# Four output banks closed together by fp32 products on 32x64 parts of the array, V gathered from GpSimd, and a reordered setup

## The chip, the cores and the metric

The kernel runs on one core of a Trainium2 chip. The metric is the device time of one execution in microseconds (us), the median of the runs shown. One execution was also recorded by the hardware profiler; all rows below are of that one.

## The reference

The input `x` holds 64 sequences of 64 tokens by 512 features. Four layers follow each other, each with a residual, and each sequence picks its own small weights by an index: `e` (of 4), `f` (of 8), `g` (of 8) and a row of 200.

```python
x = x + _L0_cond_ref(...)   # x@W_base.T + scaling[e] * (((x@Wt.T)@A[e].T)@B_w[e].T)@Wp.T   (rank 16)
x = x + _L1_cond_ref(...)   # x@W.T + scalings[f] * ((x@A[f].T)@Bm[f].T)                    (rank 16)
x = x + _L2_cond_ref(...)   # einsum('bct,bcd->bdt', x, weights2[g])     mixes the 64 tokens
x = x + _L3_cond_ref(...)   # einsum('bct,bcd->bdt', x, weights3[cond])  mixes the 64 tokens
```

All is float32. The feature layers commute with the token layers, so the kernel first mixes tokens and then applies one 512x512 matrix and a rank-32 correction chosen by `e` and `f`.

## The kernel before

Two sequences make a *pair* (128 rows), four pairs a *quad*; there are 32 pairs and 8 quads. TensorE (PE) does, for each quad: the two token matrices multiplied (`token_mix`, into `p_ps`); the tokens mixed (`mix`, into `y_ps`, 64x64 parts of the array); the rank space (`z_ps`), the product of the mixed rows with U, 128x32 parts; and the output (`o_ps`), for each pair 12 products of 128x512 with the shared matrix `g01` and 2 with V. `g01` and the mixed rows are split into a high and a low part in float32r, so 3 products per 128 features stand for one float32 product. A float32 product that is not split is recorded as two matmul records.

**The turn.** A quad is worked in two halves (`half(i, h)`), each of two pairs: the rank products of these pairs, the token mixing of the two pairs after them, then `apply` for each of the two pairs: 12 products with `g01` and 2 with V. `o_ps` has two banks, one for each pair of a half. The first half of a quad also does the next quad's `token_mix`. Quads 1 to 6 are one hardware loop (L945); 0 and 7 are written out.

**V.** A row block of V (16 rows by 512 features, high and low part side by side) depends on `e` or `f`. SyncE (SP) fetches four blocks per pair with DMAs from `v_table` in HBM (`fetch_v`, L265), 16 per quad; ScalarE (ACT) copies the 64 high rows again to the lower partitions (`double_v`, L453). The rank result `z` is likewise split: `z_half`, `z_sum`, then `z` high on ACT and `z` low on VectorE (DVE), both on the path to the V products, which wait for `zl_set` and `v_twice` (L882, L883).

**Other engines in a turn.** DVE copies `y_ps` to `y_all` (`copy_y`), makes the low part (`low_y`), and at the end of a quad adds the identity to the fourth layer's matrices (`add_w3`) and copies eight chosen 64x64 matrices (`place_w2`, L659), which the next quad's first PE instruction waits for. ACT makes the high parts (`high_y`) and copies `o_ps` out. GpSimd (POOL) copies the chosen U blocks (`place_u`, 16 small copies per quad) and gathers the fourth layer's matrices with indirect DMAs (`gather_w3`, 4 per quad). SP also loads `x` and stores the output.

**Setup.** Before the first rank product, PE makes `g01` (96 products, in `g01_step(0..3)`), and the tables U and V: transposes of `Wp` (`wpT`), `a1T`, `a0T`, `w2T`, then `v0` (from `B_w` and `wpT`, 12 products), `v0T`, `v1`, `gu1T`, `cross`, `v0g1`, `u0T` (from `a0T` and `Wt`, 12 products), `gu1`, `u0`, `up_0..3`. `ORDER` (L185) gives each step a PSUM bank; PE waits in `free_bank` until both readers of the bank's last user are done. ACT and DVE read each result in the order of `ACT_STEPS` and `DVE_STEPS`. The setup loads go out on SP's queue in the order of the code (L230 to L244), and ACT's queue carries five small ones.

Of the kernel before, what the change touches and what calls it, by code (L numbers as in the profile page):

```python
# [37 lines left out]
def build(nc, x, e0_ids, e1_ids, e2_ids, e3_ids, w_base, w_t, a0, b0, w_p, s0, w1, a1, b1, s1, w2, w3, out):  # L38
# [9 lines left out]
    with ctx:  # L48
# [3 lines left out]
        def sem(name):  # L52
# [3 lines left out]
        v_table = nc.dram_tensor("v_table", [R0 + R1, 2 * D], F32, kind="Internal").ap()  # L56
# [73 lines left out]
        z = sb("z", [PART, 2, PART], F32R)  # L130
        z_half = sb("z_half", [ZR, 2, SEQ])
        z_sum = sb("z_sum", [ZR, 2, SEQ])
        y_all = [sb(f"y_all{n}", [PART, KC, PART]) for n in range(2)]

        y_ps = ctx.enter_context(nc.psum_tensor("y_ps", [PART, 2, D], F32))
        o_ps = [ctx.enter_context(nc.psum_tensor(f"o_ps{n}", [PART, D], F32)) for n in range(2)]
        z_ps = ctx.enter_context(nc.psum_tensor("z_ps", [PART, D], F32))
        p_ps = ctx.enter_context(nc.psum_tensor("p_ps", [PART, D], F32))
        spare_ps = [ctx.enter_context(nc.psum_tensor(f"spare_ps{n}", [PART, D], F32)) for n in range(2)]

        bank = [y_ps[:, 0, :], p_ps[:, :], y_ps[:, 1, :], spare_ps[0][:, :],
                o_ps[0][:, :], o_ps[1][:, :], z_ps[:, :], spare_ps[1][:, :]]
# [5 lines left out]
        zero_set = sem("zero_set")  # L148
# [6 lines left out]
        wt_split = sem("wt_split")  # L155
        b0_in, b1_in, w2_in = sem("b0_in"), sem("b1_in"), sem("w2_in")
        w3_in = [sem(f"w3_in{n}") for n in range(3)]
        w1_plus, wb_plus = sem("w1_plus"), sem("wb_plus")
# [6 lines left out]
        iota_set, code_step, code_set, rows_set = sem("iota_set"), sem("code_step"), sem("code_set"), sem("rows_set")  # L165
        w2_placed = sem("w2_placed")
# [3 lines left out]
        z_halved, z_summed = sem("z_halved"), sem("z_summed")  # L170
        yf_set = sem("yf_set")
        u_placed = sem("u_placed")
        z_done, zh_set, zl_set = sem("z_done"), sem("zh_set"), sem("zl_set")
        v_in = [sem(f"v_in{u}") for u in range(QUAD)]
        v_twice = sem("v_twice")
        o_done, o_set = sem("o_done"), sem("o_set")
# [8 lines left out]
        ORDER = {"g1_0": 0, "g1_1": 1, "g1_2": 2, "g1_3": 3, "wpT_0": 0, "wpT_1": 1, "wpT_2": 2, "wpT_3": 3,  # L185
# [3 lines left out]

        ACT_STEPS = ["g1_0", "wb_high_0", "g1_1", "wb_high_1", "g1_2", "g1_3", "b0_high", "wb_high_2", "wb_high_3",  # L190
                     "wpT_0", "wpT_1", "wpT_2", "wpT_3", "a1T", "a0T", "wt_high", "v0", "v0T", "v1", "v1_high",
                     "gu1T", "cross_high", "v0g1", "u0T", "gu1", "u0",
                     "g01_0", "g01_1", "g01_2", "g01_3"]
        DVE_STEPS = ["g1_0", "wb_low_0", "g1_1", "wb_low_1", "g1_2", "g1_3", "b0_low", "wb_low_2", "wb_low_3",
                     "wpT_0", "wpT_1", "wpT_2", "wpT_3", "a1T", "w2T_0", "w2T", "a0T",
                     "v0T", "v1_low", "cross", "cross_low", "v0g1", "u0T",
# [10 lines left out]
        def z_of(rows):  # L207

            return z_ps[rows, 0:2 * SEQ].rearrange("p (n t) -> p n t", n=2)

        def next_half(i, h):

            return i + (h + 1) // 2, (h + 1) % 2
# [7 lines left out]
        def _(sp):  # L221
# [10 lines left out]
            for k in range(2):  # L232
                load_wb(k)
            for h in range(2):
                sp.dma_start(wp_sb[:, 2 * h:2 * h + 2, :], wp_rows[:, 2 * h:2 * h + 2, :]).then_inc(wp_in[h], 16)
            sp.dma_start(b0_sb[:, :, :, :], b0.rearrange("e (p s) r -> p e s r", s=KC)).then_inc(b0_in, 16)
            for k in range(2, KC):
                load_wb(k)
            sp.dma_start(ids[:, 3, :], e3_ids.partition_broadcast(PART)).then_inc(e3_in, 16)
            sp.dma_start(a1_sb[:, :], a1.rearrange("f r d -> (f r) d")).then_inc(a1_in, 16)  # L240
            sp.dma_start(wt_sb[:, :, :], w_t.rearrange("(c p) d -> p c d", p=PART)).then_inc(wt_in, 16)
            sp.dma_start(w2_sb[:, :, :], w2.rearrange("(n g) c d -> (g c) n d", g=2)).then_inc(w2_in, 16)
            sp.dma_start(a0_sb[:, :], a0.rearrange("e r d -> (e r) d")).then_inc(a0_in, 16)
            sp.dma_start(b1_sb[:, :, :, :], b1.rearrange("e (p s) r -> p e s r", s=KC)).then_inc(b1_in, 16)  # L244

# [6 lines left out]
            def store_last(u):  # L252
                sp.wait_ge(o_set, QUAD * (QUADS - 1) + u + 1)
                sp.dma_start(out_rows[:, PAIRS - QUAD + u, :], o_sb[:, u, :]).then_inc(o_out[u // 2], 16)

            def store(i, h):

                sp.wait_ge(o_set, QUAD * i + 2 * h + 2)
                sp.dma_start(out_rows[:, bass.ds(QUAD * i + 2 * h, 2), :],
                             o_sb[:, 2 * h:2 * h + 2, :]).then_inc(o_out[h], 16)  # L260
# [4 lines left out]
            def fetch_v(i, u):  # L265

                wait(sp, o_done, QUAD * (i - 1) + u + 1)
                code = sp.value_load(ef_code[0:1, bass.ds(QUAD * i + u, 1)], min_val=0, max_val=(E0 * E1) ** 2 - 1)
                for b in range(2):
                    e = (code >> (5 * b)) & (E0 - 1)  # L270
                    f = (code >> (5 * b + 2)) & (E1 - 1)
                    for part, row in ((0, e * RANK), (1, f * RANK + R0)):
                        to = 32 * b + 16 * part
# [3 lines left out]
            sp.wait_ge(setup_dve, DVE_DONE["v1_low"])  # L277
            sp.dma_start(v_table[R0:, :],
                         v1_parts[:, :, :].rearrange("p h d -> p (h d)").bitcast(F32)).then_inc(table_out, 16)
            sp.wait_ge(setup_dve, DVE_DONE["v0g1"])  # L280
            sp.dma_start(v_table[0:R0, :],
                         v0g1_parts[:, :, :].rearrange("p h d -> p (h d)").bitcast(F32)).then_inc(table_out, 16)
            sp.wait_ge(table_out, 32)
            sp.wait_ge(zero_set, 1 + QUAD)
            sp.wait_ge(code_set, 1)
            for u in range(QUAD):
                fetch_v(0, u)

            def half(i, h, loads=True):
                if loads:  # L290
                    load(i + 1 + h, 1 - h)
                for u in range(2 * h, 2 * h + 2):
                    fetch_v(i + 1, u)
                store(i, h)

            load(1, 0)
            for h in range(2):
                half(0, h)
            with sp.Fori(1, QUADS - 2) as i:
                for h in range(2):  # L300
                    half(i, h)
            for h in range(2):
                half(QUADS - 2, h, h == 0)

# [6 lines left out]
        def _(pool):  # L311
# [14 lines left out]
            def gather_w3(pairs):  # L326


                for j in pairs:
                    pool.indirect_dma_start(  # L330
                        out=w3_all[:, j, :], out_offset=None, in_=w3_flat,
                        in_offset=bass.IndirectOffsetOnAxis(ap=w3_rows[:, j:j + 1], axis=0)
                    ).then_inc(w3_in[min(j // QUAD, 2)], 16)

            def place_u(i, u):

                code = pool.value_load(ef_code[0:1, bass.ds(QUAD * i + u, 1)], min_val=0, max_val=(E0 * E1) ** 2 - 1)
                for b in range(2):
                    for part, e in ((0, (code >> (5 * b)) & (E0 - 1)), (1, ((code >> (5 * b)) & (EF - 1)) + E0)):
                        nc.gpsimd.tensor_copy(  # L340
                            u_sel[u % 2][:, :, b, RANK * part:RANK * part + RANK],
# [631 lines left out]
```

## Time and profile before

| | us |
|---|---|
| median of 3 runs (197.3, 198.2, 204.15) | 198.2 |
| the profiled execution's own time | 200.37 |
| its span, first to last instruction | 198.5 |
| first rank product of quad 0 | 51.57 |
| last copy of `o_ps` begins | 195.01 |

The span is 1.87 us less than the execution's own time; the rest lies outside the instructions. All rows are in us from the start of the span. PE is the engine with the most busy time. The span falls into a setup up to 51.57 us, eight turns, and a tail of 3.5 us that copies and stores the last pair.

### The profile page before, as it was taken

To read this page: it belongs to the slowest core of one execution; us is meant where nothing else is said; L and a number is where in the kernel's file an instruction comes from. 1 tells how busy PE (TensorE), PEld (TensorE's weight loads), DVE (VectorE), ACT (ScalarE), POOL (GpSimd) and SP (SyncE) were. 2 spreads that over 40 slices of the span, in tenths; PEclk is the share of its full clock that TensorE was granted. 3 is DMA by queue.
4 is the path that set the end of the run, shared out by engine and by line. 5 is a ranking of instruction groups with operands and counts; after the bars stand their busy time and mean duration, and the time that the engine had idled before them with its cause. 6 is when DMAs were issued, how large, how long until landed. Compare 5 with 4: busy or idle time off the path is not lost.

```text
span 198.5 us, 7261 instructions
## 1 busy us (share of the span) xinstructions
PE 180.8 (91%) x2304; PEld 142.6 (72%) x2304; DVE 97.2 (49%) x232; ACT 94.4 (48%) x183; POOL 71.6 (36%) x184
## 2 busy tenths in 40 slices
PE   6699899699679979999999999999999999999992
PEld 6477574577557858787777878787787778887781
DVE  1288588544681736175246607452852556154210
ACT  2365742205625645363645455463644555564521
POOL 2525787011273216513730653174147303113000
PEclk9999999769999999999999999999999999999998
DMA  3999302222362556465637373755647474753422
GB/s 86 393 361 302 134 35 102 53 64 74 93 241 58 168 167 204 125 194 159 221 110 264 100 243 109 237 169 175 190 154 235 121 254 119 226 170 84 173 73 88
DMA packets 19081, 32.39 MB, mean 163 GB/s; under 512 B 5878, under 2 KB 5878, under 8 KB 19062
## 3 DMA queue, kind: packets, MB, share of 16 engines
q1 hardware_dynamic: 17744, 31.11, 49.7%
q0 software_dynamic: 1024, 1.05, 2.0%
q8 instruction: 8, 0.13, 0.3%
q14 instruction: 11, 0.09, 0.2%
q10 hardware_dynamic: 294, 0.01, 0.1%
HBM read 22.98 MB, written 9.18 MB: 162 GB/s over the span
## 4 chain that ended last, share of the span: by engine, by line
PE 60%; issue 11%; DVE 9%; ACT 9%; DVEq 5%; DMA 2%; another core or an unknown queue 1%; SPq 0%; POOL 0%; ACTq 0%
PE o_ps L733 35%; PE y_ps L733 8%; PE z_ps L733 5%; PE spare_ps L733 4%; DVE y_all L619 4%; PE p_ps L733 4%; ACT yy L444 3%; DVEq L667 3%; DMA w_sb<-in_L_cond_W_dram 2%; DVE w_sel L667 2%; DVEq L657 1%; ACT z L477 1%; ACT v_sel L458 1%; PE y_ps L745 1%
## 5 line engine op out<-in xcount | busy, mean ns | idle before, releaser
L733 PE MATMUL o_ps<-g,yy 128*128 128x512 f32 x384 | 95.2, 397 | 0.0
L733 PEld LDWEIGHTS o_ps<-g,yy 128*128 128x128 f32 x384 | 70.8, 188 | 16.2
L340 POOL COPY u_sel<-u_tab 128x64 f32 x128 | 27.9, 241 | 89.2 <-PE z_ps L733 68.2
L330 POOL DMA_INDIRECT w_all<-in_L_cond_weights_dram,w_rows x32 | 31.6, 989 | 12.8 <-issue 9.7
L465 ACT ACTIVATE o_sb<-o_ps 128x512 f32<-128x512 f32 x32 | 19.1, 598 | 32.6 <-PE o_ps L733 30.3
L444 ACT ACTIVATE yy<-y_all 128x512 fp32r<-128x512 f32 x32 | 19.5, 632 | 25.4 <-DVE y_all L619 21.5
L633 DVE TENSOR_TENSOR z_sum<-z_ps,z_half 64x128 f32<-64x128 f32 x16 | 4.5, 283 | 49.6 <-ACT z_half L472 49.6
L626 DVE TENSOR_TENSOR yy<-y_all,yy 128x512 fp32r<-128x512 f32 x32 | 20.8, 690 | 2.8 <-ACT yy L444 1.6
L619 DVE COPY y_all<-y_ps 128x512 f32<-128x512 f32 x32 | 20.6, 686 | 0.5
L733 PE MATMUL o_ps<-v_sel,z 128*128 128x512 f32 x64 | 20.1, 394 | 0.0
L458 ACT ACTIVATE v_sel<-v_sel 64x512 fp32r<-64x512 f32 x32 | 18.9, 625 | 0.8 <-DMA v_sel<-v_table 0.2
L733 PE MATMUL y_ps<-p_now,x_raw 64*64 64x64 f32 x1024 | 18.9, 221 | 0.2 <-issue 0.2
L667 DVE COPY w_sel<-w2T 64x64 f32 x64 | 14.6, 229 | 7.0 <-issue 2.2
L733 PEld LDWEIGHTS y_ps<-p_now,x_raw 64*64 64x64 f32 x1024 | 16.6, 134 | 2.1 <-issue 0.7
L733 PEld LDWEIGHTS z_ps<-y_all,u_sel 128*32 128x32 f32 x512 | 8.5, 109 | 12.6 <-issue 12.6
L733 PE MATMUL z_ps<-y_all,u_sel 128*32 128x64 f32 x512 | 11.6, 222 | 6.1 <-issue 3.2
L641 DVE TENSOR_TENSOR z<-z_sum,z 32x128 fp32r<-32x128 f32 x32 | 9.2, 288 | 12.4 <-ACT z L477 11.9
L733 PEld LDWEIGHTS o_ps<-v_sel,z 128*128 128x128 f32 x64 | 12.0, 188 | 2.5
L477 ACT ACTIVATE z<-z_sum 32x128 fp32r<-32x128 f32 x32 | 9.9, 309 | 7.0 <-DVE z_sum L633 6.6
L450 ACT ACTIVATE p_now<-p_ps 128x256 f32<-128x256 f32 x8 | 3.1, 384 | 9.7 <-PE p_ps L733 7.6
L733 PE MATMUL o_ps<-g,wb 128*128 128x512 f32 x24 | 6.5, 409 | 0.0
L733 PE MATMUL p_ps<-w_now,w_sel 64*64 64x64 f32 x128 | 5.2, 220 | 1.1 <-DVE w_sel L667 1.1
(124 smaller groups left out, 144.4 us busy)
## 6 DMA issues: line engine op xcount, KB each, us to landing
x_raw<-in_x_dram SPq DMA_DIRECT2D x16, 512.0 KB
v_sel<-v_table SPq DMA_DIRECT2D x128, 64.0 KB, 2.1
out_dram<-o_sb SPq DMA_DIRECT2D x14, 512.0 KB, 3.1
w_sb<-in_L_cond_W_dram SPq DMA_DIRECT2D x4, 256.0 KB, 4.8
wb_sb<-in_L_cond_W_base_dram SPq DMA_DIRECT2D x4, 256.0 KB, 6.3
wp_sb<-in_L_cond_Wp_dram SPq DMA_DIRECT2D x2, 512.0 KB, 6.9
wt_sb<-in_L_cond_Wt_dram SPq DMA_DIRECT2D x1, 1024.0 KB
out_dram<-o_sb SPq DMA_DIRECT2D x4, 256.0 KB, 2.7
```

Source lines behind the costliest of these rows:

```text
L330: pool.indirect_dma_start(out=w3_all[:, j, :], out_offset=None, in_=w3_flat, in_offset=bass.IndirectOffsetOnAxis(ap=w3_rows[:, j:j + 1], a ...
L340: nc.gpsimd.tensor_copy(u_sel[u % 2][:, :, b, RANK * part:RANK * part + RANK], u_tab[:, :, bass.ds(e, 1), :].rearrange("p k a r -> p k (a r)")
L444: nc.scalar.activation(yy[u][:, :, 0, :], y_all[u % 2][:, :, :], ACT.Copy).then_inc(yh_set, 1)
L458: nc.scalar.activation(v_sel[u][ZR:, 0, :], v_sel[u][0:ZR, 0, :].bitcast(F32), ACT.Copy).then_inc(v_twice, 1)
L465: nc.scalar.activation(o_sb[:, u, :], o_ps[u % 2][:, :], ACT.Copy).then_inc(o_set, 1)
L477: nc.scalar.activation(z[rows, :, toks], z_sum[rows, :, :], ACT.Copy).then_inc(zh_set, 1)
L619: nc.vector.tensor_copy(y_all[u % 2][:, :, :].rearrange("p k (b t) -> p b k t", b=2), y_of(u)).then_inc(yf_set, 1)
L626: nc.vector.tensor_tensor(yy[u][:, :, 1, :], y_all[u % 2][:, :, :], yy[u][:, :, 0, :].bitcast(F32), ALU.subtract).then_inc(yl_set, 1)
L633: nc.vector.tensor_tensor(z_sum[:, :, :], z_of(slice(0, ZR)), z_half[:, :, :], ALU.add).then_inc(z_summed, 1)
L641: nc.vector.tensor_tensor(z[ZR + ZR // 2 * b:ZR + ZR // 2 * (b + 1), :, toks], z_sum[rows, :, :], z[rows, :, toks].bitcast(F32), ALU.subtr ...
L667: nc.vector.tensor_copy(w2_sel[rows, u, :], w2T[rows, bass.ds(g, 1), :].rearrange("p a c -> p (a c)")).then_inc(w2_placed, 1)
L733: return nc.tensor.matmul(dst, lhsT, rhs, start=start, stop=stop)
```

## The change

**V products.** V is no longer split. `v_table` holds float32 rows of 512, `z` is copied once from `z_ps` (`copy_z`, on ACT, 128x64), and the V product of each sequence is one float32 product of 32 rows by 64 columns of the array (`z_rows`), 512 wide. `o_ps` has four banks, one for each pair of a quad. The eight V products of a quad stand together at its end (`close`) and finish all four banks. In the last quad `close` comes ahead of the last pair's products with `g01`.

**V's fetch.** GpSimd gathers V with two indirect DMAs per quad (`fetch_v`), each 128 rows of 2 KB, by row numbers that DVE makes in the setup (`find_row_shift`, `find_v_rows`). It begins when the quad's second token mixing is done, which is where the products with `g01` begin. SP issues none of V's DMAs. `double_v`, `sum_z`, `low_z` and the two copies of `z` on ACT are gone.

**The turn.** `half` becomes `turn`: rank products and mixing of pairs 2 and 3, `token_mix`, `apply(0)`, `apply(1)`; rank products of pairs 2 and 3 and mixing of the next pairs 0 and 1, `apply(2)`, `apply(3)`, `close`. ACT copies banks 0 and 2 out, DVE banks 1 and 3, at the start of the next turn. `place_w2` stands earlier in DVE's turn, `add_w3` last. GpSimd's gathers of the fourth layer are 15 and 2 in the setup and 3 in each of the first five turns, after the second rank products.

**Setup.** `v0` and `u0T` are float32 products on the two column halves of the array into one bank, four each, taken in turns. The splits of `b0`, `wpT`, `a0T`, `Wt`, `v1` and `v0g1` are gone, GpSimd's subtraction of `Wt` and its memsets of `z` and `v_sel` too. `gu1T` is cut in two around `v0T`; `v0g1` comes after `gu1`; `mix(0)` comes ahead of `g01_step(3)`. DVE makes both parts of `wb` chunk 0. On SP's queue `a0` and `w2` come ahead of `Wt`, and ACT's five small loads have moved to SP. The banks in `ORDER` change with this.

```diff
-            def fetch_v(i, u):
-                wait(sp, o_done, QUAD * (i - 1) + u + 1)
-                code = sp.value_load(ef_code[0:1, bass.ds(QUAD * i + u, 1)], min_val=0, max_val=(E0 * E1) ** 2 - 1)
...
-                        sp.dma_start(v_sel[u][to:to + RANK, :, :].rearrange("p h d -> p (h d)").bitcast(F32),
-                                     v_table[bass.ds(row, RANK), :]).then_inc(v_in[u], 16)
...
+            def fetch_v(i):
+
+                wait(pool, v_done, 2 * QUAD * i)
+                for h in range(2):
+                    pool.indirect_dma_start(
+                        out=v_sel[:, h, :], out_offset=None, in_=v_table,
+                        in_offset=bass.IndirectOffsetOnAxis(ap=v_rows[:, h, i:i + 1], axis=0)
+                    ).then_inc(v_in, 16)
...
-            gather_w3(range(0, QUAD))
-            pool.wait_ge(setup_act, ACT_DONE["wt_high"])
-            nc.gpsimd.tensor_tensor(wt[:, 1, :, :], wt_sb[:, :, :], wt[:, 0, :, :].bitcast(F32),
-                                    ALU.subtract).then_inc(wt_split, 1)
-            gather_w3(range(QUAD, 2 * QUAD))
...
+            gather_w3(range(0, W3_FIRST - 2))
...
             for i in range(QUADS):
...
+                pool.wait_ge(z_done, 2 * i + 1)
+                place_u(i, 1)
+                pool.wait_ge(y_done, QUAD * i + 4)
+                fetch_v(i)
+                if i < QUADS - 1:
+                    pool.wait_ge(z_done, 2 * i + 2)
+                    place_u(i + 1, 0)
+                    first = W3_FIRST + W3_TURN * i
+                    if first < PAIRS:
+                        pool.wait_ge(y_done, QUAD * (i + 1) + 2)
+                        wait(pool, w3_more, 16 * W3_TURN * i)
+                        gather_w3(range(first, first + W3_TURN))
...
+        def z_rows(u, b):
+
+            at = SEQ // 2 * (2 * (u % 2) + (b + u // 2) % 2)
+            return slice(at, at + SEQ // 2)
...
+            def close(last=False):
+
+                for u in range(QUAD):
+                    opens = last and u == QUAD - 1
+                    for b in range(2):
+                        rows, to = z_rows(u, b), slice(SEQ * b, SEQ * b + SEQ)
+                        mm(o_ps[u][to, :], z[rows, u // 2, :], v_sel[rows, u // 2, :],
+                           opens, not opens).then_inc(v_done, 1)
...
-                pe.wait_ge(zl_set, 2 * (2 * i + u // 2 + 1))
-                pe.wait_ge(v_twice, QUAD * i + u + 1)
-
-                mm(o_ps[n][:, :], z[:, n, :], v_sel[u][:, 0, :], False, False)
-                mm(o_ps[n][:, :], z[:, n, :], v_sel[u][:, 1, :], False, True).then_inc(o_done, 1)
...
+            pe.wait_ge(wt_in, 16)
             for s in range(KC):
...
+                mm(bank_of("u0T")[0:R0, :], b0_now[:, s, :, :].rearrange("p e r -> p (e r)"), wpT[:, s, :],
+                   s == 0, s == KC - 1)
+                last = mm(bank_of("u0T")[R0:, :], a0T[:, s, :], wt_sb[:, s, :], s == 0, s == KC - 1)
             last.then_inc(setup_ps, 1)
```

The turn of DVE after the change, whole:

```python
def turn(i, first=False, ahead=True, more=True):
    if not first:
        for u in (1, 3):
            copy_out(i - 1, u)
    pass_y(i, 1)
    if ahead:
        place_w2(i + 2)
    if more:
        pass_y(i + 1, 0)
    if ahead:
        add_w3(i + 2)
```

**PE in the loop.** The rows below are the first half of a turn before: rank products, mixing, the token product, then 12 products with `g01` (in the rows `g`) and 2 with V for each pair.

```order
L733 MATMUL z_ps<-y_all,u_sel 32x64 x16
L733 MATMUL y_ps<-p_now,x_raw 64x64 x32
L733 MATMUL p_ps<-w_now,w_sel 64x64 x8
L35 REGISTER_ALU
L876 REGISTER_ALU
L733 MATMUL o_ps<-g,yy 128x512 x12
L882 ISA
L733 MATMUL o_ps<-v_sel,z 128x512 x2
L733 MATMUL o_ps<-g,yy 128x512 x12
L733 MATMUL o_ps<-v_sel,z 128x512 x2
```

And these are the second half of a turn after the change:

```order
L739 MATMUL z_ps<-y_all,u_sel 32x64 x16
L739 MATMUL y_ps<-p_now,x_raw 64x64 x32
L38 REGISTER_ALU
L896 REGISTER_ALU
L739 MATMUL o_ps<-g,yy 128x512 x23
L908 REGISTER_ALU
L909 REGISTER_ALU
L739 MATMUL o_ps<-g,yy 128x512
L739 MATMUL o_ps<-v_sel,z 64x512 x8
```

The V products have left each pair's chain; eight smaller ones stand behind the fourth pair, and the wait for `z` and V (L908, L909) stands ahead of the last product with `g01`.

**PE in the setup.** Before, from the product `v0` (`spare_ps<-wpT,b_by`) to the transposes of `gu1T`:

```order
L733 MATMUL spare_ps<-wpT,b_by 64x512 x12
L745 MATMUL y_ps<-ident,v 128x64 x4
L815 MATMUL p_ps<-ident,b_by 128x128 x4
L733 MATMUL y_ps<-wb,a1T 128x512 x12
L733 MATMUL spare_ps<-a1T,v0T 128x128 x12
L733 MATMUL y_ps<-g,v0T 64x512 x12
L733 MATMUL p_ps<-wt,a0T 64x512 x12
L745 MATMUL y_ps<-ident,gu1T 128x128 x4
```

And after the change, from the last of the four steps that make `v0` and `u0T`:

```order
L739 MATMUL z_ps<-wpT,b_now 64x512
L739 MATMUL z_ps<-wt_sb,a0T 64x512
L837 MATMUL p_ps<-ident,b_by 128x128 x4
L739 MATMUL y_ps<-wb,a1T 128x512 x6
L759 MATMUL y_ps<-ident,v 128x64 x4
L739 MATMUL y_ps<-wb,a1T 128x512 x6
L739 MATMUL z_ps<-a1T,v0T 128x128 x12
L759 MATMUL y_ps<-ident,gu1T 128x128 x4
L739 MATMUL y_ps<-g,v0T 64x512 x12
```

`u0T` has moved up beside `v0`; the transposes `v0T` stand inside `gu1T`, and `v0g1` (`y_ps<-g,v0T`) behind `gu1`.

**GpSimd in the setup.** Before, up to the first U copy (`TENSOR_LOAD`):

```order
L354 TENSOR_TENSOR w_sb<-w_sb,ident 128x128 x4
L349 TENSOR_TENSOR wb_sb<-wb_sb,ident 128x128 x2
L357 MEMSET z 128x256
L349 TENSOR_TENSOR wb_sb<-wb_sb,ident 128x128 x2
L330 DMA w_all<-in_L_cond_weights_dram,w_rows 128x64 x4
L363 TENSOR_TENSOR wt<-wt_sb,wt 128x2048
L330 DMA w_all<-in_L_cond_weights_dram,w_rows 128x64 x4
L369 MEMSET v_sel 128x512 x4
L337 TENSOR_LOAD ef_code
```

And after:

```order
L351 TENSOR_TENSOR w_sb<-w_sb,ident 128x128 x4
L346 TENSOR_TENSOR wb_sb<-wb_sb,ident 128x128 x4
L316 DMA w_all<-in_L_cond_weights_dram,w_rows 128x64 x15
L332 TENSOR_LOAD ef_code
L332 ISA x2
```

The subtraction and the memsets are gone, and 15 gathers instead of 8 stand ahead of the first U copies.

## Rows read from the trace of the kernel before

**Rows 1.** The page: busy time by engine.
```profile
PE 180.8 (91%) x2304; PEld 142.6 (72%) x2304; DVE 97.2 (49%) x232; ACT 94.4 (48%) x183; POOL 71.6 (36%) x184
```

**Rows 2.** PE's timeline, quads 1 and 5 to 7: start, us, instructions, [idle before].
```profile
72.24 0.65 PE L733 MATMUL z_ps<-y_all,u_sel 128*32 128x64 f32 x32 [1.44 <-DVE w_sel L667]
...
144.25 0.65 PE L733 MATMUL z_ps<-y_all,u_sel 128*32 128x64 f32 x32
...
154.10 0.28 PE L733 MATMUL z_ps<-y_all,u_sel 128*32 128x64 f32 x2 [0.43 <-issue]
...
162.25 0.65 PE L733 MATMUL z_ps<-y_all,u_sel 128*32 128x64 f32 x32 [0.15 <-DVE w_sel L667]
...
171.03 0.65 PE L733 MATMUL z_ps<-y_all,u_sel 128*32 128x64 f32 x32
...
179.34 0.65 PE L733 MATMUL z_ps<-y_all,u_sel 128*32 128x64 f32 x32
```

**Rows 3.** The chain that ended last: quads 5 and 6, and the end.
```profile
146.00 0.47 PE p_ps L733 x16
...
171.10 0.58 PE z_ps L733 x32
171.69 1.09 PE y_ps L733 x64
172.78 6.64 PE o_ps L733 x28
...
195.01 0.60 ACT o_sb L465
```

**Rows 4.** GpSimd's timeline in quad 4: U copies, then gathers.
```profile
127.75 0.87 POOL L340 COPY u_sel<-u_tab 128x64 f32 x4 [5.99 <-PE z_ps L733]
...
130.45 0.97 POOL L330 DMA_INDIRECT w_all<-in_L_cond_weights_dram,w_rows  x1 [0.46 <-issue]
...
134.37 0.94 POOL L330 DMA_INDIRECT w_all<-in_L_cond_weights_dram,w_rows  x1 [0.30 <-issue]
```

**Rows 5.** PE's timeline in the setup.
```profile
10.31 0.96 PE L733 MATMUL z_ps<-g,wb 128*128 128x512 f32 x3 [1.74 <-DVE wb L546]
...
19.77 2.98 PE L733 MATMUL spare_ps<-wpT,b_by 128*64 128x512 f32 x12
23.52 0.43 PE L745 MATMUL y_ps<-ident,v 64*128 64x64 f32 x4 [0.77 <-ACT v L393]
23.88 0.66 PE L815 MATMUL p_ps<-ident,b_by 128*128 128x128 f32 x4
24.29 3.08 PE L733 MATMUL y_ps<-wb,a1T 128*128 128x512 f32 x12
...
31.28 2.96 PE L733 MATMUL p_ps<-wt,a0T 128*64 128x512 f32 x12
36.34 0.71 PE L745 MATMUL y_ps<-ident,gu1T 128*128 128x128 f32 x4 [2.10 <-issue]
...
51.57 0.65 PE L733 MATMUL z_ps<-y_all,u_sel 128*32 128x64 f32 x32 [1.56 <-issue]
```

**Rows 6.** Setup stretch: us; busy PE, PEld, DVE, ACT, POOL; granted clock, DMA.
```profile
36.30:45.00 8.70, 8.65 (x28) 6.82 (x28) 3.42 (x5) 0.98 (x2) 0.91 (x5) 0.61 0.27 68
```

**Rows 7.** Timelines of the setup: DVE, then GpSimd.
```profile
31.44 4.08 DVE L667 COPY w_sel<-w2T 64x64 f32 x8 [0.27 <-issue]
...
16.63 1.13 POOL L330 DMA_INDIRECT w_all<-in_L_cond_weights_dram,w_rows  x1 [2.42 <-DVE w_rows L525]
...
31.99 1.94 POOL L369 MEMSET v_sel<- 128x512 f32 x4
```

**Rows 8.** Groups over the span: count | busy us, mean ns | idle before.
```profile
L465 ACT ACTIVATE o_sb<-o_ps 128x512 f32<-128x512 f32 x32 | 19.1, 598 | 32.6 <-PE o_ps L733 30.3 <-issue 2.3
L619 DVE COPY y_all<-y_ps 128x512 f32<-128x512 f32 x32 | 20.6, 686 | 0.5
```

More of the change, by code:

```diff
@@ L25 @@
 QUADS = PAIRS // QUAD
+W3_FIRST = 17
+W3_TURN = 3
 R0 = E0 * RANK
@@ L302, in _ @@
-            for h in range(2):
-                half(QUADS - 2, h, h == 0)
+                turn(i)
+            turn(QUADS - 2, 1)
+            turn(QUADS - 1, 0)
             for u in range(QUAD):
@@ new lines, in copy_out, with turn @@
+                nc.scalar.activation(o_sb[:, u, :], o_ps[u][:, :], ACT.Copy).then_inc(o_set, 1)
+            def turn(i, first=False):
+                if not first:
+                    for u in (0, 2):
+                        copy_out(i - 1, u)
+                copy_z(i, 0)
+                copy_p(i + 1)
+                for u in range(2, QUAD):
+                    high_y(i, u)
+                copy_z(i, 1)
+                for u in range(2):
+                    high_y(i + 1, u)
+            read("v0g1", v0g1[:, :], bank_of("v0g1")[0:R0, :])
@@ L500, in _ @@
-            for h in range(2):
-                half(0, h)
-            with act.Fori(1, QUADS - 1) as i:
-                for h in range(2):
-                    half(i, h)
-            for h in range(2):
-                half(QUADS - 1, h, last=True)
+                if t == 0:
+                    high_y(0, 1)
+            turn(0, first=True)
+            with act.Fori(1, QUADS - 1) as i:
+                turn(i)
+            for u in (0, 2):
+                copy_out(QUADS - 2, u)
+            copy_z(QUADS - 1, 0)
@@ L888, in half @@
-            def half(i, h, first=False, last=False):
-                to, part = next_half(i, h)
-                more = not (last and h == 1)
+                    if first:
+                        pe.wait_ge(setup_dve, DVE_DONE[f"g01_{k}"])
+                    mm(o_ps[u][:, :], yy[u][:, k, 0, :], g01[:, 0, k, :], k == 0 and not behind_v, False)
+                    mm(o_ps[u][:, :], yy[u][:, k, 0, :], g01[:, 1, k, :], False, False)
+                    if k == KC - 1 and ready is not None:
+                        ready()
@@ L905, in half, with reduce @@
-                done.then_inc(z_done, 1)
-                if more:
-                    mix(part)
-                if h == 0 and not first and not last:
-                    token_mix(i + 1)
-                apply(i, 2 * h)
-                if h == 0 and first:
-                    token_ready(1)
-                    token_mix(1)
-                apply(i, 2 * h + 1)
+                wait(pe, z_set, 2 * i + h)
+            def reduce(h):
+                for k in range(KC):
+                    for u in range(2 * h, 2 * h + 2):
+                        for b in range(2):
+                            done = mm(z_ps[z_rows(u, b), 0:SEQ], u_sel[u % 2][:, k, b, :],
+                                      y_all[u % 2][:, k, SEQ * b:SEQ * b + SEQ], k == 0, k == KC - 1)
+                done.then_inc(z_done, 1)
```

506 lines of the change are left out of this document (250 added, 256 removed), and 6 rows, old and new, of the table ORDER.

## The prediction

> **What bounds the kernel now.** I began with the busy shares: PE is busy for 180.8 us of the 198.5 [rows 1], so either its work or the places where it is idle must change. Next I read PE's timeline across the turns for the distance between equal instructions. Quad 5's rank products start at 144.25, quad 6's at 162.25, quad 7's at 179.34 [rows 2]: a looped turn takes 18.00, turn 6 takes 17.09. Their work is the same; what differs is that turn 6 has no gathers. In turn 5 the rank products of the second half break with 0.43 before the last two records and no releaser but "issue" [rows 2], and GpSimd's four gathers, 1.3 apart in quad 4 [rows 4], fall just ahead of such a place; I count about 0.7 of the 0.91 for that and the rest for waits such as the 0.15 for DVE's `w_sel` [rows 2]. So 17.09 is PE at work without a break, and what leaves PE leaves the turn. In the chain of waits a half is 0.58 of rank products, 1.09 of mixing and 6.64 of output, 28 products [rows 3]: 0.237 for one.
>
> Then the setup, 51.57 us [rows 5], where PE's timeline shows the breaks: 1.74 at 10.31, 0.77 at 23.52, 2.10 at 36.34 and 1.56 at 51.57. Behind the third the clock is down: over 36.30 to 45.00 PE is busy for 8.65 of 8.70 at a mean granted clock of 0.61 [rows 6], a mixture of 2.4 and 1.2 GHz, which loses 8.70 x 0.39 = 3.4. The first turn takes 72.24 - 51.57 = 20.67 [rows 2, 5].
>
> **The V products.** A turn loses 8 products of 0.237 = 1.90, and its eight closing products must be priced, for which no row shows a 512 wide product on 32 rows by 64 columns. The nearest are the small float32 products, each of two records. The token product takes 0.47 for 16 records on two tiles [rows 3]: 8 in a row on each, 59 ns for 64 columns. Mixing has 64 records on four tiles: 16 in a row on each in 1.09 [rows 3], 68 ns. The rank products have 8 in a row on each of four tiles in 0.58 [rows 3], 73 ns. A whole-array float32 transpose of 128 columns takes (24.29 - 23.88)/4 = 0.103 [rows 5], 51 ns for 64, so I read the small ones as a slow record of some 60 to 70 ns with the tiles side by side, not as fast ones in a queue. Eight times wider at mixing's rate is 0.545; the eight products stand on eight different tiles, so two records in a row on each: X = 1.09. Bounds: 0.94 at the token product's rate; 2.18 if just four tiles work at once, as many as the rows show. A turn is then 17.09 - 1.90 + 1.09 = **16.28**.
>
> The Trainium skill, "TensorEngine Tiling (Array Packing)", Restrictions and Gotchas, says that different row tiles can't use one PSUM bank at a time. Here the two products of a pair share a bank but not its partitions, since they lie on different columns as well, so by the letter of that rule nothing is lost; the token product's two tiles in one bank took 0.47 together and don't tell.
>
> **What covers the rest of the turn** (times from its start). The wait for a free bank moves to the turn's start: DVE copies banks 1 and 3 out at 0.69 each as its copies of `y_ps` [rows 8], ACT banks 0 and 2 at 0.60, all by about 1.5; the first output product comes at 2.2. Behind DVE's copies stand its copies of `y_ps` for the second half; they end near 5, and the next rank products stand at 7.9: cover 3. DVE's whole turn is 2 copies out, 4 copies, 4 subtractions of the same size, `add_w3` and `place_w2`, some 10.3 of 16.3; GpSimd's 16 U copies at 0.22 [rows 4] with their code, five gathers at 1.3, 11.6. V's gathers are issued by about 6 and have until 15.2. `copy_z` replaces four steps with one and has the 5.7 of 24 products to land in. SP loses 128 DMAs on which nothing else stood. All this I cost at nothing; a missing cover would show as idle PE at 7.9 or at the close.
>
> GpSimd's gathers remain in turns 0 to 4, three of the fourth layer and two of V. I take 0.3 for each of the five looped turns between nothing and the 0.7 of before: the three come late in the second half, when PE has 24 long products queued.
>
> **The setup.** Step by step to the first rank product:
> - `g01`'s first products need just one part of `wb`, which DVE makes itself, in place of the 1.74 break: -0.8.
> - `v0` and `u0T`, 24 products in 2.98 + 2.96 [rows 5], or 5.8 from start to start, become four float32 products on each column half: 8 records in a row of 0.47 (59 ns x 8) = 3.8: -2.0. Bounds 1.9 (records at 0.237) and 7.5 (the halves one after the other).
> - The 0.77 before `v0T` goes, as half of `gu1T` stands there: -0.8.
> - The 2.10 before `gu1`: its bank waited for a read that stood on DVE behind `place_w2(0)`, 4.08 us long [rows 7]; GpSimd's memset of `v_sel`, 31.99 to 33.93 [rows 7], lies in the middle of it and 2.5 of the 4.08 are one copy there. Both the memset and the read are gone: -2.1.
> - Without that idle PE should keep 2.4 GHz: -3.4, all or nothing.
> - The 1.56 before the first rank product was a wait for the last `g01` parts and `copy_y`; now mixing stands ahead of `g01_step(3)` and `apply` takes `g01` a part at a time: -1.6.
> - Added: `token_mix(0)` waits for `up_0`, queued on DVE behind `place_w2(0)`: +0.5 (0 to 2). `a0`, `w2` and the small loads stand ahead of `Wt` on SP's queue: +0.3 (0 to 0.8, the distance by which PE comes earlier to `Wt`).
>
> Sum -9.9: the first rank product at **41.7** (40 to 46). GpSimd has 15 gathers there instead of 8: from 16.63 [rows 7] at 1.3 each to 36.2, plus 2.6 for the U copies makes 38.8, so these are covered by 2.9 and no more.
>
> **The sum.** Setup -9.9. Turn 0: 20.67 to 16.28, -4.4, since its `g01` and token product no longer stand between halves. Turns 1 to 5: 90.0 to 5 x (16.28 + 0.3) = 82.9, -7.1. Turn 6: -0.8; turn 7: 195.01 - 179.34 = 15.67 [rows 2, 3] less 0.8. The tail stays. Together -23.0. The profiled execution's own 200.37 becomes 177.4; it lies 2.2 above the median, to which the same difference applies: 198.2 - 23.0 = **175**.
>
> **Rivals.**
> - *Four at a time.* The closing runs at X = 2.18: 8 x 1.09 more, **184**. For: no row shows more than four tiles at work. Against: nothing in them shows that four is a limit.
> - *In a row (slower).* The second record of a product must wait for its first on the same tile, and what is queued behind may not overtake it; then a closing is nine records of 0.545, X = 4.9: 8 x 3.8 = 30.5 more, **205**, and slower from X = 4.0 on (175 + 8 x 2.9 = 198). Against it: mixing would be 32 x 0.056 = 1.8 by this and takes 1.09; the rank products 0.95 and take 0.58. For it: both have eight or more products behind each other, and here only eight stand at all. The Trainium skill, "TensorE: Matmul & The Clock Gate", Part 3, states that matmuls keep program order at start and end; by that this is what would come, and the mixing row speaks against it, as far as 64 columns go.
> - *The setup doesn't shrink.* If PE again stands idle for about 2 us (the U copies behind 15 gathers are the likeliest cause) the clock may fall as it did at 36.34: 2.1 + 3.4 come back, **180.5**.
> - *The gathers break each turn twice*, as V's two are gathers now also: 0.7 twice in eight turns less the 1.5 counted, +9.7, **185**.
>
> **How the numbers follow.** The forecast 0.70 (170 to 181 with its own bounds), four at a time 0.10, in a row 0.05, setup 0.10, gathers 0.05. 175 is the likeliest; 169 to 187 takes in all but the rival in a row, and two of the smaller ones together. About 2% is what a measurement of this kernel can tell from no change, so 194 to 202 is the same: that needs half of the rival in a row, 0.02, and beyond it slower, 0.04. Faster 0.94.
>
> **What would show it.** Right: rank products of quad 0 near 41.7 with the clock at 1.0 before them; a closing of 1.1 in PE's timeline; 16.3 from turn to turn; no idle before `gu1`. Wrong: a closing near 2.2 or 4.9; gaps at the start of a closing, which would be V's gathers or `copy_z`; a wait for `u_sel` near 40; PE breaking off behind GpSimd's gathers in the first half of a turn.

## The result, and the profile after

The change makes the kernel faster: 186.4 us, the median of 10 runs (185.6 to 188.4), 0.939 of before, whose 10 runs in the same rounds have a median of 200.1, with a 95% interval of 0.933 to 0.945. Some executions of the same kernel show a lower granted clock and take a few per cent longer: the ratios here and below leave them out, the medians don't. The profiled execution took 186.05 with a span of 184.0, 14.3 and 14.5 less than before's, where 23.0 was forecast. The turns gave a little more than forecast; the setup gave nothing.

PE's timeline of after, columns as in [rows 2]: the setup, then the starts of turns and two closings.

```profile
19.60 0.61 PE L739 MATMUL z_ps<-wpT,b_now 128*64 128x512 f32 x1 [0.87 <-DVE a0T L584]
...
22.66 0.59 PE L739 MATMUL z_ps<-wt_sb,a0T 128*64 128x512 f32 x1
23.18 0.66 PE L837 MATMUL p_ps<-ident,b_by 128*128 128x128 f32 x4
...
25.18 0.46 PE L759 MATMUL y_ps<-ident,v 64*128 64x64 f32 x4
25.57 1.67 PE L739 MATMUL y_ps<-wb,a1T 128*128 128x512 f32 x6
30.31 1.91 PE L739 MATMUL z_ps<-a1T,v0T 128*128 128x128 f32 x12 [3.07 <-ACT v0T L385]
34.55 1.09 PE L759 MATMUL y_ps<-ident,gu1T 128*128 128x128 f32 x4 [2.33 <-issue]
...
51.99 0.65 PE L739 MATMUL z_ps<-y_all,u_sel 128*32 128x64 f32 x32
...
67.15 1.11 PE L739 MATMUL o_ps<-v_sel,z 32*64 32x512 f32 x16
68.20 0.65 PE L739 MATMUL z_ps<-y_all,u_sel 128*32 128x64 f32 x32
...
148.56 1.11 PE L739 MATMUL o_ps<-v_sel,z 32*64 32x512 f32 x16
149.68 0.65 PE L739 MATMUL z_ps<-y_all,u_sel 128*32 128x64 f32 x32
...
165.88 0.65 PE L739 MATMUL z_ps<-y_all,u_sel 128*32 128x64 f32 x32
```

The closings last 1.11. Turn 0 takes 68.20 - 51.99 = 16.21 (20.67 before), turns 1 to 5 together 149.68 - 68.20 = 81.5 (90.0 before), turn 6 16.20 (17.09 before) [rows 2, 5]. But the first rank product comes at 51.99, where before had it at 51.57. Up to 27.24 PE is well ahead: before had `u0T`'s 12 products still to do when its `gu1T` ended. Then it stands for 3.07, and again for 2.33. The chain of waits of after shows what it stood for (start, us, what):

```profile
23.90 0.59 ACT u0T L385
24.50 4.32 another core or an unknown queue
28.84 0.61 ACT v0T L385
...
31.64 7.17 another core or an unknown queue x2
38.85 0.70 DVE cross_all L541
```

ACT reads `v0T` at 28.84, though by PE's rows the transposes ended at 25.18 + 0.46 = 25.64; DVE reads `cross` at 38.85, though its products ended at 30.31 + 1.91 = 32.22. ACT and DVE were free and waited; what came late is PE's own signal that it was done. The trace's record of the semaphore that PE raises bears this out: it goes up at 28.82 and at 38.75, each time just before the engine that waited goes on. No instructions were being fetched in either wait: the trace has no such transfer from 25 to 30 or from 31 to 48.9. A signal to PE isn't late: ACT's copy of `gu1T` ends at 34.40 and the transposes behind it start at 34.55. In these stretches GpSimd does one thing, its 15 gathers, which end at 36.11; these are the first and the last:

```profile
17.54 1.10 POOL L316 DMA_INDIRECT w_all<-in_L_cond_weights_dram,w_rows  x1 [2.41 <-DVE w_rows L496]
...
35.17 0.94 POOL L316 DMA_INDIRECT w_all<-in_L_cond_weights_dram,w_rows  x1 [0.30 <-issue]
```

The idle PE then loses its clock. Stretches of after, columns as in [rows 6]:

```profile
27.24:30.31 3.07, 0.00 (x0) 0.03 (x1) 0.82 (x2) 1.47 (x2) 2.16 (x4) 1.00 0.09 24
31.00:36.00 5.00, 2.67 (x14) 2.31 (x14) 0.55 (x4) 0.60 (x1) 3.78 (x5) 0.53 0.24 79
```

Before had 4 gathers at 16.63 to 21.7 and 4 more after its long subtraction, so no row of more than four.

### The profile page after: what moved, and what is told of

Its sections match the earlier page's. It is cut to its first block, busy times and chain, and to the rows that moved or that the text cites. A ratio compares the mean times of both kernels' runs of the same rounds, so it can differ in the third digit from the quotient of the medians.

```text
span 184.0 us, 6429 instructions
## 1 busy us (share of the span) xinstructions
PE 169.5 (92%) x2360; PEld 129.6 (70%) x2360; DVE 90.0 (49%) x213; ACT 48.6 (26%) x97; POOL 81.5 (44%) x194
## 4 chain that ended last, share of the span: by engine, by line
PE 78%; another core or an unknown queue 6%; issue 4%; DVE 3%; DMA 3%; ACT 2%; SPq 1%; DVEq 1%; POOL 0%
PE o_ps L739 60%; PE y_ps L739 9%; PE z_ps L739 5%; DMA wb_sb<-in_L_cond_W_base_dram 3%; PE p_ps L739 2%; SPq L230 1%; PE y_ps L806 1%; DVEq L668 0%; DVE u_tab L541 0%; DVE cross_all L541 0%; DVE v_rows L527 0%; DVE v0T L541 0%; DVE g L541 0%; ACT cross L388 0%
## 5 line engine op out<-in xcount | busy, mean ns | idle before, releaser
L739 PE MATMUL o_ps<-g,yy 128*128 128x512 f32 x384 | 92.2, 395 | 0.0
L676 DVE COPY o_sb<-o_ps 128x512 f32<-128x512 f32 x15 | 9.7, 686 | 34.6 <-PE o_ps L739 34.6
L325 POOL DMA_INDIRECT v_sel<-v_table,v_rows x16 | 17.8, 1115 | 6.3 <-issue 6.3
L441 ACT ACTIVATE o_sb<-o_ps 128x512 f32<-128x512 f32 x16 | 8.7, 595 | 37.9 <-PE o_ps L739 37.9
L668 DVE COPY w_sel<-w2T 64x64 f32 x64 | 12.5, 196 | 12.0 <-issue 6.7
L435 ACT ACTIVATE z<-z_ps 128x64 f32<-128x64 f32 x16 | 3.7, 229 | 35.9 <-PE z_ps L739 35.9
L739 PE MATMUL o_ps<-g,wb 128*128 128x512 f32 x48 | 12.0, 400 | 0.7 <-DVE wb L571 0.5
L739 PEld LDWEIGHTS o_ps<-g,wb 128*128 128x128 f32 x48 | 8.7, 188 | 3.2 <-ACT g L385 0.7
L739 PE MATMUL o_ps<-v_sel,z 32*64 32x512 f32 x128 | 8.9, 613 | 0.0
L739 PEld LDWEIGHTS p_ps<-w_now,w_sel 64*64 64x64 f32 x128 | 4.5, 135 | 1.7 <-DVE u_tab L541 1.7
```

The lines of the kernel that those rows point to most:

```text
L325: pool.indirect_dma_start(out=v_sel[:, h, :], out_offset=None, in_=v_table, in_offset=bass.IndirectOffsetOnAxis(ap=v_rows[:, h, i:i + 1], ...
L435: nc.scalar.activation(z[:, h, :], z_ps[:, 0:SEQ], ACT.Copy).then_inc(z_set, 1)
L441: nc.scalar.activation(o_sb[:, u, :], o_ps[u][:, :], ACT.Copy).then_inc(o_set, 1)
L668: nc.vector.tensor_copy(w2_sel[rows, u, :], w2T[rows, bass.ds(g, 1), :].rearrange("p a c -> p (a c)")).then_inc(w2_placed, 1)
L676: nc.vector.tensor_copy(o_sb[:, u, :], o_ps[u][:, :]).then_inc(o_set_dve, 1)
L739: return nc.tensor.matmul(dst, lhsT, rhs, start=start, stop=stop)
```

## The experiments

Theory **Row**: while GpSimd issues a long row of gathers, what PE signals reaches the other engines late, and PE itself may not go on. Rivals: **Nest** (the signals are late because `v0T`'s transposes stand inside `gu1T`'s open products) and **Order** (the new order or its code is slower, whatever GpSimd does). All ratios are to runs of before taken beside the experiment (medians 200.1 to 201.4); "first rank product" is that of quad 0 in PE's timeline of the profiled run.

**1. Eight gathers in the setup, the rest in the turns.**

```diff
-W3_FIRST = 17
-W3_TURN = 3
+W3_FIRST = 8
+W3_TURN = 4
...
-            gather_w3(range(0, W3_FIRST - 2))
+            gather_w3(range(0, W3_FIRST))
...
                 fetch_v(i)
+                    gather_w3(range(first, first + 2))
...
                     place_u(i + 1, 0)
...
-                        gather_w3(range(first, first + W3_TURN))
+                        gather_w3(range(first + 2, first + W3_TURN))
```

> After, with 8 of the fourth layer's gathers in the setup instead of 17 and 4 in each of the first six turns (two behind V's, two behind the second U copies). Theory Row (while GpSimd issues a long row of gathers, PE's signals reach ACT and DVE up to 5 us late): the eight end near 27.6 instead of 36.1, so PE's signals are late by at most 2 us once; first rank product of quad 0 at 42 to 46 instead of 52.0, no half clock, time 176 to 180. Theory Nest (the signals are late because v0T's transposes stand inside gu1T's open products): first rank product at 52, time as after, 186. Theory Order (it is the new order or the code itself, whatever GpSimd does): 52 and 186 too.

First rank product 45.10. One signal is late, `v0T`'s: the transposes end at 27.28, the eighth gather at 27.30, and ACT (then DVE, which needs ACT's copy) goes on at 28.84:

```profile
28.84 0.60 ACT L386 ACTIVATE v0T<-y_ps 128x512 fp32r<-128x512 f32 x1 [2.69 <-remote]
```

The setup does what Row says. The time, 0.921 (0.912 to 0.931), 185.7 us, misses Row's 176 to 180 and is the 186 of Nest and Order, though the setup isn't theirs; experiment 2 shows where Row's gain went.

**2. The same, in rows of four.**

```diff
-            gather_w3(range(0, W3_FIRST - 2))
+            gather_w3(range(0, QUAD))
+            pool.wait_ge(setup_act, ACT_DONE["gu1T"])
+            gather_w3(range(QUAD, W3_FIRST))
```

> The same, but the second four of the eight gathers wait until ACT has read gu1T, so that no row in the setup is longer than four. Theory Row: no signal of PE is late between 23 and 35 us, first rank product at 41 to 44, time 174 to 178. Nest and Order: first rank product at 52, time 186.

No signal is late and the clock stays at 1.00 from 18 us on; the first rank product is at 42.97, 9.0 earlier than in after, with the same instructions of PE, ACT and DVE in the same order. ACT's read of `v0T`, then PE's turn 0:

```profile
26.25 0.60 ACT L388 ACTIVATE v0T<-y_ps 128x512 fp32r<-128x512 f32 x1 [1.17 <-PE y_ps L762]
```

```profile
42.97 0.65 PE L742 MATMUL z_ps<-y_all,u_sel 128*32 128x64 f32 x32
...
51.37 0.33 PE L742 MATMUL y_ps<-p_now,x_raw 64*64 64x64 f32 x5
52.05 0.21 PE L742 MATMUL y_ps<-p_now,x_raw 64*64 64x64 f32 x1 [0.35 <-issue]
52.76 1.14 PE L742 MATMUL y_ps<-p_now,x_raw 64*64 64x64 f32 x58 [0.49 <-issue]
...
60.53 0.65 PE L742 MATMUL z_ps<-y_all,u_sel 128*32 128x64 f32 x32
```

Yet the time is 0.921 (0.914 to 0.929), 185.0 us, where Row gave 174 to 178: the six turns with gathers take 148.77 - 42.97 = 105.8 or 17.6 each, 1.35 more than after's 16.28, 8.1 in all. Each now has four gathers in a row (V's two and two more), and PE breaks off in mixing about when the fourth of them ends. So a row of four held nothing in this setup and cost 1.35 in a turn. Nest and Order fall here, by the first rank product. The fourth gather of turn 0:

```profile
50.91 0.94 POOL L316 DMA_INDIRECT w_all<-in_L_cond_weights_dram,w_rows  x1 [0.30 <-issue]
```

**3. The kernel before with a long row.** The seven added gathers write a tile that nothing reads.

```diff
             gather_w3(range(QUAD, 2 * QUAD))
+            for j in range(7):
+                pool.indirect_dma_start(
+                    out=w3_spare[:, j, :], out_offset=None, in_=w3_flat,
+                    in_offset=bass.IndirectOffsetOnAxis(ap=w3_rows[:, j:j + 1], axis=0)
+                ).then_inc(w3_more, 16)
```

> The kernel before with seven more gathers (into a spare tile that nothing reads) behind the second four of its setup, which makes a row of eleven from 27.2 to about 41. Theory Row: signals of PE in 32 to 41 us (u0T, gu1, up_0 to up_3) reach ACT and DVE up to 5 us late and the first rank product moves from 51.6 to 55 to 60. Nest and Order: PE's signals stay prompt; the first rank product moves by no more than 1 to 2 us (GpSimd's memset of v_sel and U copies come later).

Row gives it: 1.018 (1.006 to 1.031), first rank product 55.16. PE's transposes of `gu1T` end at 36.27 and ACT reads them at 40.60, so that PE stands for 3.77:

```profile
40.60 0.60 ACT L400 ACTIVATE gu<-y_ps 128x512 f32<-128x512 f32 x1 [4.46 <-issue]
```

```profile
41.34 1.19 PE L740 MATMUL y_ps<-cross,u0T 128*128 128x512 f32 x2 [3.77 <-issue]
```

**4. `v0T` ahead of `gu1T`, not inside it.**

```diff
-            gu1T_part(range(0, 2))
...
             flip("v0T", v0, KC, R0)
-            gu1T_part(range(2, KC)).then_inc(setup_ps, 1)
+            gu1T_part(range(0, KC)).then_inc(setup_ps, 1)
```

> After, with v0T's transposes ahead of all of gu1T's products instead of inside them. Theory Row: signals stay late, first rank product at 50 to 54. Theory Nest: signals prompt, first rank product at 41 to 44, time 176.

Now it is `gu1T`'s signal that comes late, by 9.8 (products end at 27.54, ACT's read is at 37.38), after the 15 gathers are over. First rank product 53.26, 0.935 (0.925 to 0.945). Nest falls here too.

```profile
38.12 1.09 PE L759 MATMUL y_ps<-ident,gu1T 128*128 128x128 f32 x4 [9.00 <-issue]
```

**5 to 7. The same 15 gathers, with breaks.** What about the row matters? Each of these changes the one line `gather_w3(range(0, W3_FIRST - 2))` of after: a wait for the landing after each four; after each two; a fill of an unused tile after each four.

```diff
-            gather_w3(range(0, W3_FIRST - 2))
+            for j in range(0, W3_FIRST - 2, QUAD):
+                if j:
+                    pool.wait_ge(w3_in[min(j // QUAD - 1, 2)], 16 * QUAD * max(1, j // QUAD - 2))
+                gather_w3(range(j, min(j + QUAD, W3_FIRST - 2)))
```

```diff
+                if j:
+                    for n in range(3):
+                        nc.gpsimd.memset(pause[:, 3 * (j // QUAD) - 3 + n, :], 0.0)
```

> After, the 15 gathers ahead of the U copies kept, but after each four GpSimd waits until those four have landed. Theory Outstanding (PE's signals are late while more than about four gathers are on their way): signals prompt, first rank product at 43 to 45, time 177 to 179. Theory Continuous (what counts is that GpSimd issues gathers without other work between them): the pauses of some 2 us let the signals through, late by less than 2 us each, first rank product at 43 to 48, 177 to 182. Theory Number (each gather costs the setup its share, however they are spread): 52 and 186.

> The same with a wait after each two. Outstanding and Continuous: signals prompt, first rank product at 42 to 44 unless GpSimd itself ends too late for the U copies (15 gathers of 1.25 and seven waits of about 2 make 33, to 50.5; then the U copies are what the first rank product waits for, 53). Number: 52.

> After, with GpSimd filling an unused tile for some 1.5 us after each four of the 15 gathers, without a wait for them to land. Outstanding: the gathers stay on their way, signals late as in after, first rank product at 50 to 54. Continuous: first rank product at 43 to 46, time 177 to 180. Number: 52.

With the wait for landing after each four: first rank product 46.77, 0.915 (0.897 to 0.933), 181.2 us. With the 1.5 fill and no wait: 46.00, 0.919 (0.882 to 0.957), 182.5 us. With a wait after each two no signal is late, but GpSimd gets to the U copies only at 50.75 and the first rank product is at 52.96: 0.957 (0.939 to 0.975). Theory Number falls. What remains late in the first two kernels is one break of 1.2 in mixing, behind the last three gathers; with the landing waits, and then the first rank product with a wait after each two:

```profile
43.17 0.71 PE L742 MATMUL y_ps<-p_now,x_raw 64*64 64x64 f32 x25 [1.18 <-issue]
...
46.77 0.65 PE L742 MATMUL z_ps<-y_all,u_sel 128*32 128x64 f32 x32
```

```profile
52.96 1.08 PE L743 MATMUL z_ps<-y_all,u_sel 128*32 128x64 f32 x32 [10.05 <-issue]
```

The fill alone doesn't part Outstanding from Continuous, as it is about as long as the wait for landing: from the end of the fourth gather to the next one 1.63 with the fill, 1.73 with the wait, 0.30 without a break. The DMA packets of after do part them. Its fifth gather is issued from 22.70 to 23.64 and its packets move from 24.34 to 25.02, those of the sixth from 25.60 to 26.09, and so on through the row (columns as in [rows 6], the last two the share of the DMA engines and GB/s):

```profile
24.34:25.02 0.68, 0.68 (x4) 0.37 (x2) 0.49 (x1) 0.16 (x1) 0.55 (x1) 1.00 0.19 48
25.02:25.60 0.58, 0.58 (x6) 0.36 (x5) 0.20 (x1) 0.00 (x0) 0.41 (x1) 1.00 0.00 0
25.60:26.09 0.49, 0.49 (x3) 0.45 (x3) 0.00 (x0) 0.00 (x0) 0.49 (x1) 1.00 0.22 67
```

So while the signals were late no more than three gathers were on their way at a time, and Outstanding falls; Continuous, that GpSimd issues gathers without other work between them, is what is left.

The first rank products of experiments 1, 5 and 7 hold a second loss that isn't the row's. The clock fell at 20 to 23 us, ahead of any late signal, and `v0` and `u0T` took 5.3 instead of 3.6; no run shows why. The two stretches, in experiment 7 and in 12:

```profile
19.98:25.26 5.28, 5.28 (x16) 1.75 (x16) 3.42 (x10) 0.00 (x0) 4.50 (x7) 0.68 0.66 231
```

```profile
19.77:23.36 3.59, 3.58 (x16) 1.25 (x17) 3.30 (x9) 0.00 (x0) 2.98 (x4) 1.00 0.82 310
```

Experiment 5 also shows how long gathers take to land: GpSimd's next row begins 1.73 after the fourth ends, 2.67 after it starts. The Trainium skill, "DMA: Bandwidth & Descriptors", Anatomy of one DMA — SWDGE (gpsimd) path, puts the fixed cost of such a DMA at about 2 us; the trace is near that.

```profile
32.40 0.94 POOL L316 DMA_INDIRECT w_all<-in_L_cond_weights_dram,w_rows  x1 [1.73 <-DMA w_all<-in_L_cond_weights_dram,w_rows]
```

**8. Five in a row in a turn.** The same gathers as after; only the three of a turn stand elsewhere.

```diff
                 fetch_v(i)
                 if i < QUADS - 1:
+                    first = W3_FIRST + W3_TURN * i
+                    if first < PAIRS:
+                        wait(pool, w3_more, 16 * W3_TURN * i)
+                        gather_w3(range(first, first + W3_TURN))
                     pool.wait_ge(z_done, 2 * i + 2)
                     place_u(i + 1, 0)
-                    first = W3_FIRST + W3_TURN * i
-                    if first < PAIRS:
-                        pool.wait_ge(y_done, QUAD * (i + 1) + 2)
-                        wait(pool, w3_more, 16 * W3_TURN * i)
-                        gather_w3(range(first, first + W3_TURN))
```

> After, with the three gathers of the fourth layer in a turn directly behind V's two, ahead of the second U copies: five in a row in each of the first five turns. If a row of more than about four holds PE back, a turn grows from 16.3 to 17.3 to 17.9 as with the four in each turn of the kernel with eight in the setup: 191 to 194. If those turns grew because the U copies or the fourth layer's matrices came late and not by the row, it stays at 186 to 188.

Row, but far dearer than expected: the five turns take 18.8 to 20.4, the kernel 1.048 (1.030 to 1.066) of before, 207.8 us. In turn 0 mixing breaks three times, of which two are shown, and the clock falls behind it (24 products in 7.32 instead of 5.74):

```profile
62.57 0.35 PE L738 MATMUL y_ps<-p_now,x_raw 64*64 64x64 f32 x5 [0.44 <-issue]
64.02 0.96 PE L738 MATMUL y_ps<-p_now,x_raw 64*64 64x64 f32 x48 [1.09 <-issue]
64.91 7.32 PE L738 MATMUL o_ps<-g,yy 128*128 128x512 f32 x24
```

**9 and 10. Short breaks.** 12 gathers ahead of the U copies, 5 behind, with a fill of 128x256 after each four or each three, which makes 0.50 from the end of one gather to the next instead of 0.30.

```diff
-            gather_w3(range(0, W3_FIRST - 2))
+            def gather_rows(lo, hi, row):
+                for j in range(lo, hi, row):
+                    if j > lo:
+                        nc.gpsimd.memset(pause[:, j, :], 0.0)
+                    gather_w3(range(j, min(j + row, hi)))
+            gather_rows(0, 12, 4)     # 10: gather_rows(0, 12, 3)
...
             place_u(0, 0)
-            gather_w3(range(W3_FIRST - 2, W3_FIRST))
+            gather_rows(12, W3_FIRST, 3)
```

> After, with 12 of the fourth layer's gathers ahead of the first U copies and 5 behind them, a short fill of an unused tile (128 by 256) between each four ahead and after three of the five behind. If a short pause is enough and a row of four is harmless in the setup: no signal late, first rank product at 42.5 to 44, time 176 to 178. If the pause must be as long as the 1.5 of the kernel with long pauses: signals late by 1 to 5 us, first rank product at 46 to 52.

> The same with the fill after each three gathers. If three in a row never hold PE back and a short pause clears the count: 42.5 to 43.5 and 175.5 to 177.5, at most 1 better than with rows of four. If the pause is too short, as with rows of four.

A short break isn't enough: first rank product 45.84 and 49.52, `cross`'s signal late by 3.8 and 5.8 (6.6 in after), and the five behind the copies break turn 0 to pieces (13.4 and 13.8 for a first half of 7.8). 0.948 (0.939 to 0.956) and 0.950 (0.942 to 0.959). What the short break is worth isn't shown, as no run has twelve gathers without one. DVE's read of `cross` in experiment 9, whose products ended at 28.87:

```profile
32.70 0.69 DVE L548 TENSOR_TENSOR cross_all<-z_ps,owner 128x512 f32<-128x512 f32 x1 [4.03 <-PE y_ps L746]
```

**11. Four tiles.** Two closing products on each of four tiles.

```diff
-            at = SEQ // 2 * (2 * (u % 2) + (b + u // 2) % 2)
+            at = SEQ // 2 * (2 * (u % 2) + b)
```

> After, with the rows of z and V arranged so that the eight closing products of a turn lie on four of the eight tiles of 32 by 64, two on each. If the eight of after run side by side and a tile works off its own records in a row, the closing grows from 1.1 to 2.2 and the time by 8 times 1.1, to 195. If no more than four work at a time anyway, it stays at 1.1 and 186.

The closing takes 1.95, the kernel 193.1 us, 0.975 (0.963 to 0.986). So the eight of after did run side by side.

```profile
68.14 1.95 PE L739 MATMUL o_ps<-v_sel,z 32*64 32x512 f32 x16
```

**12. Fourteen and three.** Fills of 1.5 after each four, 14 gathers ahead of the U copies and 3 behind.

> The kernel with pauses of 1.5 us after each four gathers, with 14 instead of 15 gathers ahead of the first U copies and 3 instead of 2 behind them. If a row has to be longer than four, counted without a pause of 1.5, to hold PE back: GpSimd is done with the 14 about 1.3 us earlier, the two records of mixing that waited 1.2 us there go on, first rank product at 43.5 to 45 instead of 46.0, time 177 to 180 (0.89 to 0.91 of before). If the break in mixing belongs to the gathers behind the U copies, three there make it longer: 46 to 48, 181 to 183.

179.4 us, 0.898 (0.893 to 0.903), the lowest time of all, though the intervals of experiments 5 and 7 reach it; first rank product 43.88, as expected, but not for the reason expected. Against experiment 7 it comes 2.1 earlier, and 1.7 of that is the clock in `v0` and `u0T`, ahead of anything that the edit changes; from the end of `u0T` on, the two take 20.74 and 20.52. Short breaks remain ahead of it and in turn 0, behind its three gathers (16.21 in after, 17.45 here):

```profile
40.32 0.68 PE L744 MATMUL y_ps<-p_now,x_raw 64*64 64x64 f32 x23 [0.48 <-issue]
...
43.88 0.65 PE L744 MATMUL z_ps<-y_all,u_sel 128*32 128x64 f32 x32
```

## Why the prediction was wrong, and where it was right

- **The step that failed is the setup's sum of -9.9**, and in it the sentence on cover: that 15 gathers are "covered by 2.9 and no more" priced them by when GpSimd is done with them (36.2 forecast, 36.11 measured), as if they cost nobody else anything. The runs showed that a row of them holds PE's signals, by 3.2, then 6.6 us, and that the idle PE then loses its clock: from 18 us to the first rank product PE is idle for 8.5 of 34.0 at a mean clock of 0.90, against 1.7 of 25.0 at 1.00 with the row broken (experiment 2). Of the 9.0 between them 6.8 are idle PE and 2.2 slower work. The setup came out at +0.4; with the row broken it is -8.6 (42.97, experiment 2, eight gathers ahead of the U copies) or -7.7 (43.88, experiment 12, fourteen) where -9.9 was forecast, so the other terms were close to right.
- The evidence lay in [rows 2, 4]: the break of 0.43 behind four gathers, releaser "issue". I took it as a price per gather row in a turn and didn't carry it to a row of 15 in the setup. The `place_w2(0)` copy of 2.5 in [rows 7] I put down to the memset; experiment 3, where the memset comes after 40, bears that out, as its first copy takes 0.41, but there `place_w2(0)` breaks by 0.33 and 0.53 beside the gathers and takes 3.1, against 2.2 in after.
- **-3.4 for the clock** was all or nothing, and nothing: PE stood idle for 3.07 first. The rival that the setup doesn't shrink has this form, but its cause (late U copies) didn't occur, and its 5.5 was half of the 10.3 lost.
- `v0` and `u0T`: 3.8 forecast, 23.18 - 19.60 = 3.6. They began at 19.60 and not at 19.0, for DVE's copy of `a0T` (0.87), not for `Wt` (in experiments 5, 7 and 9 it was `Wt`, by 0.5 to 0.8).
- **The closing**, X = 1.09: 1.11. Four at a time (2.18) and in a row (4.9) are out, and experiment 11 prices the former at 1.95. In the trace the first records of all eight products start within 0.05 us and the second ones 0.48 behind them, as the term had it. The Trainium skill's "TensorE: Matmul & The Clock Gate", Part 3, taken as strict order, would have given the 4.9; these runs don't bear that out at 512 columns either.
- **The turn**, 16.28: 16.20 to 16.36. Turn 0 -4.5 (-4.4 forecast), turns 1 to 5 -8.5 (-7.1), turn 6 -0.9 (-0.8). The 0.3 for gathers in each looped turn was not needed, since V's two and the three of the fourth layer are parted by the U copies; experiment 8 shows what it costs if they aren't. No cover within a turn failed.
- The time lies in the range, but only since that reached to the rivals. Two of these, 184 and 185, come nearest to 186.4, and that is luck: the closing and the looped turns that they rest on came out as forecast.

What holds the signals isn't settled. GpSimd's unbroken row of gathers is shown as the cause, and that some 1.5 us of other work after each four frees the signals in the setup where a fill of 0.3 doesn't. How long a row must be isn't: four held nothing in experiment 2's setup but cost 1.35 in each of its turns, and three behind the U copies broke PE's work in experiment 12. The path on which PE's signals and the gathers meet isn't in the trace. The Trainium skill, "SBUF — State Buffer", two separate sides, says that PE and ACT never wait for another engine's port; by that such a port isn't it, and no run here shows what it is.

## What to carry to other kernels

An engine's work can cost others without a wait between them: before a row of GpSimd's gathers is lengthened, look in the trace at what PE and PE's readers do around the rows that are there, and treat an unexplained "issue" break behind one as a price that grows with the row. In this kernel it paid to break rows after four with 1.5 us of other work, and to keep gathers of two kinds from standing behind each other. A gain in a setup is lost twice if an idle PE also loses its clock.

## What the runs showed of the hardware

- Signals from PE were up to 9.8 us late (experiment 4), while those of ACT and DVE to PE came within 0.2 in the same traces; behind a long row the last late one came 0.1 (experiment 3, 11 gathers), 1.5 (experiment 1, 8) and 2.7 us (after, 15) after GpSimd's last gather.
- The same 32 gathers and 16 of V cost 203.6 us of span or 176.9, by where they stand and what parts them alone (experiments 8 and 12).
- Eight float32 products on eight tiles of 32x64 run in the time of two records of 0.55, 1.11; two column halves of the array took 8 records of 512 columns each in 3.6, 0.43 per record, at the same time.
